# One stage order for all engines becomes one order per engine, and the conditioning rows move to another buffer

## The diff under test

The list of stages becomes five lists, one for each engine. No stage is added or left out. `c_rep` now lies in `gate[1]`, so the keys of element 0 no longer share a buffer with it. Two waits for `hlo_ready` are added on TensorE, in `project_h` and in `values`.

```diff
-def stage_order():
-    order = [("norm1_stats", 0), ("norm1", 0), *rhs(0, 1, 2), ("first_modulation", 0), ("norm1_stats", 1),
-             ("logit_weights", 0), ("modulate1", 0), (("round_weights", 0), 0), ("norm1", 1), ("decay_logits", 0),
-             ("modulate1", 1), (("round_weights", 1), 0), ("queries", 0), ("decay_logits", 1), *rhs(3),
-             ("queries", 1), ("second_modulation", 0), (("round_weights", 3), 0), *rhs(4, 5)]
-    order += both(*parts("decay_parts", range(2))) + [(("round_weights", 2), 0)] + both("raw_gates")
-    order += rhs(6, 7) + both(*parts("decay_parts", range(2, 7)), "decay_sums")
-    order += [("keys", 0), *rhs(8, 9), ("keys", 1), *rhs(10, 11, 12), ("head_constants", 0), ("gate_signed", 0),
-              ("query_sums", 0), ("query_sums", 1), ("values", 0), *rhs(13, 14, 15), ("values", 1)]
...
-              (("keep_clock", 10), 0), (("norm2_stats", 0), 1), (("norm2_stats", 1), 1), ("token_shift", 0), (("mix", 0), 0), (("mix", 1), 0), ("ffn_keys", 0),
+def stage_orders():
+    return dict(
+        sync=[
+            ("values", 1), ("queries", 1), ("decay_sums", 0), ("decay_sums", 1), (("scores", 1), 1), (("scores", 3), 1),
+            (("attention_out", 0), 0), (("attention_out", 0), 1), ("ffn_out", 0), ("ffn_out", 1)],
...
+        scalar=[
...
+            1), ("decay_products", 1), (("exponents", 0), 0), (("chunk_states", 2), 0), ("gate_copies", 1),
+            (("exponents", 0), 1), (("chunk_states", 2), 1), (("exponents", 1), 1), ("query_eps", 1), (("exponents", 1),
...
+        tensor=[
+            ("modulate1", 0), ("decay_logits", 0), ("second_modulation", 0), ("queries", 0), ("modulate1", 1), ("keys",
+            0), ("decay_logits", 1), ("raw_gates", 0), ("values", 0), ("queries", 1), ("keys", 1), ("key_decays", 0),
+            ("values", 1), ("key_tokens", 0), ("gate_products", 0), ("key_decays", 1), ("key_tokens", 1),
+            ("decay_products", 0), ("gate_products", 1), ("chunk_products", 0), (("exponents", 0), 0),
+            ("decay_products", 1), ("chunk_products", 1), (("exponents", 0), 1), (("scores", 0), 0), (("scores", 0), 1),
...
+        vector=[
+            ("norm1_stats", 0), ("norm1", 0), ("first_modulation", 0), ("logit_weights", 0), ("norm1_stats", 1),
+            ("modulate1", 0), (("round_weights", 0), 0), ("decay_logits", 0), (("round_weights", 1), 0),
+            (("decay_parts", 0), 0), ("norm1", 1), ("second_modulation", 0), (("round_weights", 3), 0), (("decay_parts",
+            1), 0), ("query_sums", 0), ("modulate1", 1), (("decay_parts", 2), 0), ("head_constants", 0),
+            (("decay_parts", 3), 0), (("round_weights", 2), 0), ("decay_logits", 1), (("decay_parts", 0), 1),
...
+            0), 0), (("head_norm", 1), 1), (("norm2_stats", 1), 0), (("add_input", 0), 1), ("norm2", 0), (("add_input",
+            1), 1), (("norm2_stats", 0), 1), ("token_shift", 0), (("mix", 0), 0), (("mix", 1), 0), (("norm2_stats", 1),
+            1), (("mix", 2), 0), ("norm2", 1), (("mix", 3), 0), (("ffn_squares", 0), 0), ("token_shift", 1), (("mix",
...
-        c_rep = k_buf[0][:, 0, 1:1 + HALVES * P].rearrange("p (k m) -> p k m", k=HALVES)
+        c_rep = gate[1][:, 0:HALVES * P].rearrange("p (k m) -> p k m", k=HALVES)
...
             def project_h(e, dst, w, half):
+                pe.wait_ge(hlo_ready[e], HALVES)
...
             def values(e):
                 pe.wait_ge(w_rest, REST_ORDER.index(3) + 1)
+                pe.wait_ge(hlo_ready[e], HALVES)
```

More of the change, by code:

```diff
@@ new lines, in stage_orders @@
+def stage_orders():
[3 more added lines that the diff above has]
+            (("attention_out", 0), 0), (("attention_out", 0), 1), ("ffn_out", 0), ("ffn_out", 1)],
+        gpsimd=[
+            ("query_decays", 1), ("query_decays", 0), ("gated_outputs", 0), ("gated_outputs", 1), (("split_weights", 2),
+            0), (("silu_gate", 0), 0), (("silu_gate", 0), 1), (("silu_gate", 1), 0), (("split_weights", 0), 0),
+            (("silu_gate", 1), 1), (("split_weights", 1), 0), ("token_shift", 0), ("token_shift", 1), ("ffn_out", 0)],
+        scalar=[
+            ("norm1", 0), (("arg_constants", 0), 0), (("arg_constants", 1), 0), (("arg_constants", 2), 0), ("modulate1",
+            0), (("round_weights", 0), 0), (("round_weights", 1), 0), ("norm1", 1), (("arg_constants", 3), 0),
+            ("decay_logits", 0), (("round_weights", 3), 0), (("arg_constants", 4), 0), (("arg_constants", 5), 0),
+            (("arg_constants", 6), 0), ("queries", 0), ("modulate1", 1), (("arg_constants", 7), 0), (("round_weights",
+            2), 0), (("arg_constants", 8), 0), (("arg_constants", 9), 0), ("keys", 0), ("decay_logits", 1),
+            (("arg_constants", 10), 0), (("arg_constants", 11), 0), (("value_copies", 0), 0), (("arg_constants", 12),
+            0), ("raw_gates", 0), (("value_copies", 1), 0), (("arg_constants", 13), 0), ("queries", 1),
+            (("arg_constants", 14), 0), ("keys", 1), (("value_copies", 0), 1), ("key_tails", 0), (("value_copies", 1),
+            1), ("key_tokens", 0), (("arg_constants", 15), 0), ("scale_logs", 0), ("gates", 0), ("key_scale", 0),
+            ("key_tails", 1), ("key_tokens", 1), ("scale_logs", 1), ("key_scale", 1), ("decay_products", 0), ("gates",
+            1), ("decay_products", 1), (("exponents", 0), 0), (("chunk_states", 2), 0), ("gate_copies", 1),
+            (("exponents", 0), 1), (("chunk_states", 2), 1), (("exponents", 1), 1), ("query_eps", 1), (("exponents", 1),
+            0), ("query_eps", 0), (("exponents", 2), 0), (("exponents", 2), 1), (("silu_exp", 0), 1), (("silu_exp", 0),
+            0), (("silu_log", 0), 0), (("silu_log", 0), 1), (("exponents", 3), 0), (("silu_gate", 0), 1), (("exponents",
+            3), 1), (("heads_out", 0), 0), (("exponents", 4), 0), (("exponents", 4), 1), (("silu_gate", 0), 0),
+            (("exponents", 5), 0), (("exponents", 5), 1), (("heads_out", 0), 1), (("silu_exp", 1), 1), (("silu_log", 1),
+            1), (("exponents", 6), 1), (("exponents", 6), 0), (("silu_exp", 1), 0), (("silu_log", 1), 0), (("silu_gate",
+            1), 1), (("silu_gate", 1), 0), (("head_norm", 0), 1), (("exponents", 7), 0), (("exponents", 7), 1),
+            (("head_norm", 0), 0), (("heads_out", 1), 0), (("heads_out", 1), 1), (("head_norm", 1), 0), (("head_norm",
+            1), 1), ("norm2", 0), ("modulate2", 0), ("norm2", 1), (("relu", 0), 0), (("relu", 1), 0), ("modulate2", 1),
+            (("split_operand", 0), 1), (("split_operand", 1), 1), (("split_operand", 2), 0), ("sigmoid", 0), (("relu",
+            0), 1), (("split_operand", 3), 0), (("relu", 1), 1), (("split_operand", 2), 1), (("split_operand", 3), 1),
+            ("sigmoid", 1)],
+        tensor=[
[4 more added lines that the diff above has]
+            ("decay_products", 1), ("chunk_products", 1), (("exponents", 0), 1), (("scores", 0), 0), (("scores", 0), 1),
+            (("exponents", 1), 0), (("exponents", 1), 1), (("attend", 0), 0), (("scores", 1), 0), (("attend", 0), 1),
+            (("scores", 1), 1), (("exponents", 2), 0), (("exponents", 2), 1), (("attend", 1), 0), (("scores", 2), 0),
+            (("attend", 1), 1), (("scores", 2), 1), (("exponents", 3), 0), (("exponents", 3), 1), (("attend", 2), 0),
+            (("scores", 3), 0), (("attend", 2), 1), (("scores", 3), 1), (("exponents", 4), 0), (("exponents", 4), 1),
+            (("attend", 3), 0), (("scores", 4), 0), (("attend", 3), 1), (("scores", 4), 1), (("exponents", 5), 0),
+            (("exponents", 5), 1), (("attend", 4), 0), (("scores", 5), 0), (("attend", 4), 1), (("scores", 5), 1),
+            (("exponents", 6), 0), (("exponents", 6), 1), (("attend", 5), 0), (("scores", 6), 0), (("head_eps", 0), 0),
+            (("head_norm", 0), 0), (("attend", 5), 1), (("scores", 6), 1), (("exponents", 7), 0), (("head_eps", 0), 1),
+            (("exponents", 7), 1), (("head_norm", 0), 1), (("attend", 6), 0), (("scores", 7), 0), (("attend", 6), 1),
+            (("scores", 7), 1), (("head_eps", 1), 0), (("head_eps", 1), 1), (("attend", 7), 0), (("attend", 7), 1),
+            (("head_norm", 1), 0), (("head_norm", 1), 1), (("attention_out", 0), 0), (("attention_out", 1), 0),
+            (("attention_out", 0), 1), (("attention_out", 1), 1), ("modulate2", 0), (("keep_clock", 5), 0),
+            (("keep_clock", 10), 0), ("ffn_keys", 0), ("modulate2", 1), ("receptance", 0), ("ffn_keys", 1),
+            ("receptance", 1), ("ffn_out", 0), ("ffn_out", 1)],
+        vector=[
[4 more added lines that the diff above has]
+            (("decay_parts", 3), 0), (("round_weights", 2), 0), ("decay_logits", 1), (("decay_parts", 0), 1),
+            (("decay_parts", 1), 1), (("decay_parts", 4), 0), (("decay_parts", 5), 0), (("value_copies", 0), 0),
+            ("raw_gates", 0), (("decay_parts", 6), 0), (("decay_parts", 2), 1), (("value_copies", 1), 0),
+            (("decay_parts", 3), 1), (("decay_parts", 4), 1), (("decay_parts", 5), 1), ("key_tokens", 0),
```

(37 more changed lines are left out.)

## What the kernel has to compute

```python
mod = (silu(c) @ wmod).reshape(16, 6, 1, 256)
sa, ca, ga, sb, cb, gb = ...                      # ga, gb: size at least 0.25
h = layernorm(x) * (1 + ca) + sa
q, k, v = rmsnorm(h @ Wq), rmsnorm(h @ Wk), rmsnorm(h @ Wv)
g, gt = h @ Wg, log_sigmoid(h @ Wgt) / 16
o = chunk_gate_retention(q, k, v, gt, 64)         # 16 heads of 16
x = x + ga * ((silu(g) * rmsnorm(o)) @ Wo)
h = layernorm(x) * (1 + cb) + sb
x_prev = shift_by_one_token(h)
xr, xk = mu_r * h + (1 - mu_r) * x_prev, mu_k * h + (1 - mu_k) * x_prev
x = x + gb * (sigmoid(xr @ W_r) * (square(relu(xk @ W_k)) @ W_v))
```

## Where the time went without the edit

| what | before |
| --- | --- |
| median of three runs | 148.7 us (148.68 to 148.72) |
| the profiled execution | 149.25 us |
| span of its slowest core | 147.7 us (the cores: 144.9 to 147.7) |
| TensorE (PE) busy | 122.6 us, 83% |
| VectorE (DVE) busy | 107.3 us, 73% |
| ScalarE (ACT) busy | 92.7 us, 63% |
| GpSimd (POOL) busy | 35.8 us, 24% |
| chain that ended last | PE 46%, DMA 18%, DVE 13%, DMA issue on the sync queue (SPq) 8% |

### Profiler output for the unedited kernel

The page is one execution under the profiler, slowest core; times in us unless marked ns, Lnnn a source line. Parts: engine busy times, 40 slices in busy tenths (PEclk is TensorE's granted clock), DMA queues, the critical chain, the costliest instruction groups (busy, mean ns, idle before and its releaser), DMA issues.

```text
span 147.7 us, 3769 instructions; the slowest of 8 cores (144.9 to 147.7 us)
## 1 busy us (share of the span) xinstructions
PE 122.6 (83%) x1239; PEld 85.9 (58%) x1239; DVE 107.3 (73%) x220; ACT 92.7 (63%) x183; POOL 35.8 (24%) x61
## 2 busy tenths in 40 slices
PE   0996499989996698963749999899989977999980
PEld 0363288866895577541336666564657733757970
DVE  5463876239997978899965679961547999699472
ACT  5995147997697858778552989946472162746500
POOL 6655100000000000049970069260000030020060
PEclk9999659995999779999555999999999999999997
DMA  2889995000693616900000201100072000000026
GB/s 59 140 264 307 288 321 190 8 2 0 190 306 94 108 36 199 300 13 2 0 4 18 57 13 40 32 0 4 0 215 76 0 0 0 0 4 0 2 71 213
DMA packets 11443, 13.21 MB, mean 89 GB/s; under 512 B 1984, under 2 KB 8224, under 8 KB 11424
## 3 DMA queue, kind: packets, MB, share of 16 engines
q1 hardware_dynamic: 11424, 12.97, 31.0%
HBM read 5.79 MB, written 1.05 MB: 46 GB/s over the span
## 4 chain that ended last, share of the span: by engine, by line
PE 46%; DMA 18%; DVE 13%; SPq 8%; issue 7%; ACT 5%; DVEq 1%; ACTq 0%
PE ps L1047 8%; PE ps L1100 7%; DMA x_buf<-in_L_attn_x 6%; DMA q_diag<-chunk_decay 6%; DMA state_diags<-chunk_decay 6%; PE ps L1139 5%; PE ps L865 4%; PE ps L1067 3%; SPq L488 3%; PE ps L916 3%; SPq L512 3%; PE ps L1111 3%; PE ps L1090 2%; DVE state_diags L413 2%; PE ps L1031 2%
## 5 line engine op out<-in xcount | busy, mean ns | idle before, releaser
L1047 PE MATMUL ps<-q_diag,k_buf 128*64 128x256 f32 x128 | 19.0, 424 | 0.0
L1396 DVE TENSOR_TENSOR x_buf<-ps,x_buf 128x512 f32<-128x512 f32 x16 | 10.8, 687 | 6.8 <-PE ps L1047 4.8
L603 POOL TENSOR_TENSOR h_buf<-late,h_buf 128x512 f32<-128x512 f32 x2 | 2.9, 1450 | 49.0 <-ACT chunk_decay L744 49.0
L1067 PE MATMUL ps<-x_buf,v_pairs 128*32 128x64 f32 x256 | 8.9, 241 | 6.0 <-DVE x_buf L1396 3.5
L852 PE MATMUL ps<-chunk_keep 128*128 128x512 bf16 x35 | 10.9, 470 | 3.5 <-DVE chunk_keep L1176 3.5
L780 ACT ACTIVATE x_buf<-ps,kv_scale_log 128x256 f32<-128x256 f32 x32 | 12.5, 478 | 0.7 <-PE ps L1031 0.6
L1067 PEld LDWEIGHTS ps<-x_buf,v_pairs 128*32 128x32 f32 x256 | 5.8, 118 | 11.2 <-issue 11.2
L1047 PEld LDWEIGHTS ps<-q_diag,k_buf 128*64 128x64 f32 x128 | 8.7, 148 | 4.3 <-issue 1.3
L642 ACT ACTIVATE arg_rhs<-mask_rhs,head_bias 128x512 bf16<-128x512 bf16 x16 | 10.4, 710 | 0.0
L399 POOL TENSOR_TENSOR q_diag<-k_buf 128x512 f32<-128x512 f32 x2 | 2.7, 1326 | 27.7 <-ACT k_buf L807 27.7
L852 PEld LDWEIGHTS ps<-chunk_keep 128*128 128x128 bf16 x35 | 3.9, 114 | 8.6 <-issue 6.5
(11 more groups left out here) (194 smaller groups left out, 336.1 us busy)
## 6 DMA issues: line engine op xcount, KB each, us to landing
q_diag<-chunk_decay SPq DMA_DIRECT2D x1, 2048.0 KB, 8.7
state_diags<-chunk_decay SPq DMA_DIRECT2D x1, 1792.0 KB, 8.3
state_diags<-in_L_wmod SPq DMA_DIRECT2D x4, 256.0 KB, 7.5
v_pairs<-chunk_decay SPq DMA_DIRECT2D x1, 1024.0 KB, 8.3
state_diags<-in_L_attn_x SPq DMA_DIRECT2D x2, 512.0 KB, 5.0
out<-k_buf SPq DMA_DIRECT2D x3, 256.0 KB, 2.9
x_buf<-in_L_attn_x SPq DMA_DIRECT2D x2, 256.0 KB, 4.0
x_buf<-in_L_attn_x SPq DMA_DIRECT2D x1, 512.0 KB, 9.4
```

The lines of the kernel that those rows point to most:

```text
L1047: last = mm(pair_scores(e, 0, c, parity), kT[e][:, half, cols], q_diag[e][:, parity::2, cols], start=True, stop=True)
L1067: last = mm(heads_of(e, half)[32 * q:32 * q + 32, cols], v_pairs[e][:, c, t, half * PAIRS + q, :], probs[e][:, u % 2, first:first + CHUNK] ...
L1396: v.tensor_tensor(part, bank(e, 0), part, ALU.mult).then_inc(probs_ready[e], 1)
```

## Timing with the edit

Faster: a run takes 3.0% less time than it did.

The kernel takes 144.26 us (144.19 to 144.58) against 148.71 us before: a ratio of 0.9702, interval 0.9676 to 0.9728, so 4.45 us less. The kernel before ran beside each later experiment too, and its median there was between 149.46 and 150.92 us; experiments are therefore compared by their ratio to it and by their traces. Ratios with an interval are of fast runs alone, those without one are of the medians of all runs.

The account below looks back on a forecast made before the run. No single engine was taken to bound the kernel: TensorE paces projections, attention loop and feed-forward tail, VectorE about 62 to 76 us. Sum: 148.7 - 3.7 (up to the last state copy) - 1.4 (tail) = 143.6 us, between 140.3 and 147.4.

Parts of the forecast that it names:

- The fill of the states: Projections: zero fill issued first on its queue ends at 54.0 us, so the second decay exponential's wait until 63.82 us disappears.
- The value copies: Projections: about half of VectorE's 7.22 us of copies (3.6 us) moves ahead, with the second modulation earlier; counted 2.5 us.
- The state copies: Before the attention loop's second half: the last state copy, ending at 75.8 us, ends about 3.7 us sooner.
- The tail: Feed-forward tail: first element's mixes go ahead of 1.8 us of the second element's statistics; counted 1.4 us.
- The loop: Attention loop: it keeps its work, so nothing was counted for it.
- The slower side: In-order engines stand behind late waits, 1.5 us per phase, and fills start after 37 us: 150 us; slower given 0.09.

## Looking back

### Why the prediction came out right in the time, and where its steps failed

The main cause of the measured 4.45 us is that VectorE gets the first element's decay parts and query sum in the early projections, at a time when it stood idle before. Between the first decay logits and the second element's first attend its idle time fell from 10.2 to 5.4 us on the same core, at 48.0 and 47.4 us of busy time; 4.3 us of that fall lie before 31 us. The prediction let TensorE set the pace in the projections and VectorE only from about 62 us. In the trace before, VectorE was busy for 40.1 of the 43.4 us from 31 us to that attend, so work that it did not do before 31 us found little room behind.

With those five stages alone put back behind the second element's decay logits, the undisturbed cores (here and below those on which TensorE made the second modulation in 1.84 us) took 56.9 us from the logits to that attend, against 52.9 us in the change and 58.5 us on the mean core before: 4.0 of 5.6 us are lost. The kernel took 150.56 us, 1.0150 times the time of the kernel before (1.0037 to 1.0262), so nothing of the gain in the time was left; a part of that is the half clock told below, as its three slowest cores needed 62.3 us for the stretch. With the new lists kept up to the first attend and the old order behind it, the kernel took 145.26 us beside 149.46 us, so most of the gain lies ahead of the attention loop. Two things were not tried: the old order with these five stages alone moved up, and the moved conditioning rows with the two added waits, which were part of every run with the new lists.

The forecast was 143.6 us for a measured 144.26 us. It comes out within 0.7 us because terms that were too large and terms that were missing cancel, and that is luck:

- **The fill of the states.** It was said that ScalarE's wait for the zero fill of the states, which ended at 63.82 us, disappears when the fill goes ahead of the query rows. It does: the fill landed near 51 us (54.0 us were forecast). But ScalarE had waited only 0.67 us for it. With the fill moved alone in the old order the ratio was 1.0044 (0.9985 to 1.0102). In the new lists its place is needed: put back late, ScalarE waits 2.12 us for it, and the stretch from the logits to the attend grows by 1.3 us on cores at full clock.
- **The value copies.** It was said that half of the 7.22 us of copies moves ahead and that this, with the earlier second modulation, brings 2.5 us. The step failed in what it moved: with the first element's values put back late, that stretch grew by 0.8 us only on undisturbed cores. The idle time that was read, 2.61 us in front of the second modulation, was where the room lay; what fills it are the decay parts and not the copies, which come later, when VectorE is busy anyway.
- **The state copies.** VectorE's last copy of the chunk states, which the second element's first attend awaits, was to end 3.7 us sooner: 2.5 us by the value copies, and 1.2 us by the fill and an earlier state scan, for which no working was given. It ended 2.6 us sooner on the slowest cores compared; the attend behind it began 5.65 us sooner on the mean of all cores. The forecast size lies between the two, for partly other reasons.
- **The tail.** 1.4 us were counted for putting the first element's mixes, which the feed-forward product awaits, ahead of the second element's statistics. The step failed: from output product to feed-forward product the mean core took 13.3 us before and 13.5 us after, and with the old order put back from the output product on the ratio was 0.9674 (0.9579 to 0.9769), that of the change. The wait that was removed, 1.84 us in front of the feed-forward product, came back as waits of 0.64 and 0.47 us further up and as a longer way to the first element's normalisation.
- **The loop.** Nothing was counted, and 1.6 us were won on the mean core (33.6 to 32.0 us): 0.6 us with the earlier stages and 1.0 us with the loop's own new order. On undisturbed cores it is 1.2 us (32.45 us); the slowest core of the change, which came late, took 31.3 us.
- **The slower side.** It was feared that the in-order engines stand behind waits that come late. On core 7 of the change VectorE has no wait over 0.9 us between the logits and the attend. On its slowest core it stood 2.79 us in front of the first element's query sum, for a cost that the prediction left out when it let all operations keep their durations. The second modulation, sixteen two-column products, now comes right behind the first decay logits. On some cores, one in the change's profile and two or three in others with the same early order, it ran at a granted clock of 0.50 in 3.4 us or more instead of 1.84 us, the half clock lasted on (to about 26 us on the change's slowest core), the queries behind it came late, and those cores ended last. With the modulation behind the queries every core made it in 1.84 us, the slowest core came to 141.3 us, and the kernel took 141.58 us at a ratio of 0.9414 (0.9344 to 0.9483). So the mean core gained 7.3 us, and the time, which is the slowest core's, only 4.45 us.

### What to carry to other kernels

When in-order engines are given orders of their own, look at the engine that is nearly full in the next stretch and ask for its idle time in this one: work that can be brought into that idle time is the gain, and a wait that heads the chain (here a fill of 8.3 us, waited for 0.67 us) may be worth nothing by itself and still be needed afterwards. Read the stages of all cores, not of the slowest alone: here the mean core gained 7.3 us, and what the time lost of that showed only as one to three cores at half clock.

### What the runs showed of the hardware that was not expected

**The clock behind a short wait.** On the slowest core of the change TensorE had been idle for 3.28 us when the decay logits came; the granted clock was 0.50, the lower of its two levels (1.2 GHz), from 16 to 24 us and 0.73 in the next four. In the profiles of the change and of four experiments with the modulation in its early place (the first element's values late, its decay parts late, the old order from the loop on, the old order from the output product on) the cores with a modulation of 3.40 us or more, ten of forty, were always the slowest ones of their run. The length of the wait alone does not decide: another core of the change waited 3.06 us and made its modulation in 2.11 us, while with the old order from the loop on a core waited 1.08 us in front of its logits and made it in 3.55 us, at a granted clock of 0.50. The Trainium skill says on the page "TensorE: Matmul & The Clock Gate", section "What's actually happening", that the gate is set by how busy the engine has been recently; the trace of the change's slowest core agrees, as the clock fell after an idle stretch (0.50 behind 3.28 us), and it came back sooner where the queries followed the logits (by 23 us on the slowest core of that run) than where the modulation did (about 26 us).

**VectorE beside GpSimd.** In the kernel before, the first state scan on VectorE began at 63.78 us and took 2.28 us; after the change it took 1.21 us. In the first case a GpSimd product, reading on-chip memory like the scan, was under way from 63.36 to 64.98 us (1.20 us of overlap); in the second GpSimd had not begun. VectorE's and GpSimd's timelines of before, then VectorE's of after:

```profile
63.78 2.28 DVE L1364 TENSOR_TENSOR_SCAN state<-chunk_decay,late 128x512 f32<-128x512 f32 x1
```
```profile
63.36 1.62 POOL L603 TENSOR_TENSOR h_buf<-late,h_buf 128x512 f32<-128x512 f32 x1 [47.76 <-ACT chunk_decay L744]
```
```profile
62.25 1.21 DVE L1390 TENSOR_TENSOR_SCAN state<-chunk_decay,late 128x512 f32<-128x512 f32 x1
```

The Trainium skill says on the page "SBUF — State Buffer", section "Who interferes with whom", that a VectorE instruction with two inputs in that memory contends with a GpSimd instruction that reads it, and in the section "Summary: rules for kernel authors" that the second one to issue waits until the first has finished; the trace agrees, with 1.07 us lost in 1.20 us of overlap. No run moved the GpSimd product by itself, so this is read from two traces and not tried.
